# An attention and expert-layer block on eight cores: the narrow query units written out in another order, key turns one step later, the first output projection moved

## The chip, the cores and the metric

The kernel runs on all 8 cores of one Trainium2 chip. Each core has the engines TensorE (PE, with its weight loads shown apart as PEld), VectorE (DVE), ScalarE (ACT), GpSimd (POOL) and SyncE (SP), and 16 DMA engines. The metric is the device time in microseconds of the slowest core. Every engine has its own program and runs it strictly in the order written; between engines there are only semaphores, so an instruction whose semaphore is not there yet holds everything behind it on its engine.

## The reference, cut to what matters

```python
x = x + attn(layernorm(x))          # x: [2, 4096, 2048]
x = x + ffn(layernorm(x))

# attn: 16 heads, 4 key heads, 32 "semantic" + 32 rotated "geometric" columns per head
remote = T - 1024                    # 3072 keys, averaged in blocks of 64 -> 48 pooled keys
k2 = concat([k[:remote].reshape(48, 64).mean, k[remote:]])
scores = (q_sem @ k_sem2 + q_geo @ k_geo2) / sqrt(32) * exp(logit_scale)
scores = where(k_pos <= pos, scores, -1e9)
out = softmax(scores) @ v2 ; return out @ Wo

# ffn
y = relu(h @ up_w)**2 @ down_w + (h @ expert_weight) * sum(top2(h @ gate_w))
return layernorm(y) * gamma + beta
```

A core takes one of the two sequences and eight query tiles of 128 rows, numbered 0 to 7 in order of position. A query before position 3072 sees pooled keys alone. Those are tiles 0 to 5: the narrow units, with 49, 16, 24, 32, 40 and 48 key columns per head. Tiles 6 and 7 also see local keys: the wide units, one per tile and head, 32 of them.

## The kernel before, in words

**Token stage.** Thirty-two token tiles are loaded and normalized (DVE or ACT), transposed or pooled on PE (`token_groups`) and copied out of PSUM by ACT. Between the groups PE makes key and value products (`project` with wkvb, one local tile at a time, at the step in `KVSTEP`) and query products of tiles 0 to 5 (`QFIRST`). A local key tile is copied out by ACT (L1269, L1271), rotated by POOL (four instructions, L442 to L447), and then turned: PE transposes it (`turn`, L656) and ACT copies it to KT2 (`turned`, L1209). `ktstep` (L309) says at which step it is turned; `b7` is the common list of key and query turns, and PE and ACT run their turns at the head of a step, or from its second group on where a step has two. The last step is 34 (PPSTEP), where PE also makes the pooled products (L759 to L770).

**Narrow stage, the one that is changed.** For a narrow unit u PE makes 16 small score products into PSUM banks 0 and 1 (`narrow_scores`, L674); DVE takes the mask's minimum (L1044), a row maximum (L1049) and subtracts it (L1051); ACT takes the exponential (L1288); DVE sums (L1063), inverts (L1065) and scales (L1067); PE transposes the probabilities in two groups into banks 4 and 5 (`narrow_transposes`, L686), ACT copies them (L1302), PE multiplies by the values into banks 6 and 7 (`narrow_values`, L703), ACT copies the result to OTv (L1309). There is one set of banks for each of these, so `narrow_scores(u)` waits for the minimum of unit u-1 (s_na), the transposes of u for the copies of u-1 (s_nte) and the values of u for the output copies of u-1 (s_no). Into this stage fall the query products of tiles 6 and 7 (`late_queries`, 16 products of 512 columns each, L632). DVE copies each out with a scale (`queries`, L980), POOL rotates a tile once both its halves are there (`query_rope`), PE turns it in two groups (L663, entries NB7 to NB7+3 of b7) and ACT copies them (L1213).

The order is written as one loop `for a in range(9)` on PE, one on ACT, and `for a in range(7)` on DVE: scores of unit a, transposes of a-2, values of a-3. The late product (7,0) comes after the transposes of unit 0, (7,1) after the values of unit 1. DVE runs `queries` of the late products at the head of rounds 1, 3 and 5, ahead of the minimum of units 1, 3 and 5. `wide_scores(0)` and `(1)` come in rounds 6 and 7.

**Wide stage.** After the narrow stage PE waits for all narrow copies (s_nte 12, s_no 12) and for the output weights wov (d_wo, 4 MB, issued by POOL at L489 once the pooled products are done), and then runs 35 rounds. A round holds scores, transposes and values of wide units and one quarter of an output projection (`output_projection(tt, seg, bank)`, eight products of 512 columns, L553). DVE adds each to x (`residual`, L943 and L946). The projection of tile 0, quarter 0, goes to bank 6 in round 0, quarter 1 to bank 7 in round 1.

**Behind it** stand the expert products (L607) and eight groups of the large layer (L894, L914), which are nearly all PE. All their transfers are issued on semaphores of the stages before them, none on a clock time.

## Time and profile before

| what | us |
|---|---|
| median of the runs (1418.58 to 1419.83) | 1419.16 |
| the profiled execution, its own time | 1427.91 |
| span of its slowest core (core 0) | 1426.4 |
| spans of the other cores | 1414.4 to 1422.4 |
| PE busy in the span | 1295.9 |
| DVE, ACT, POOL busy | 499.1, 324.2, 234.7 |

In the profiled execution the narrow stage lies between 209.3 us, where the pooled products end, and 258.2 us, where the first output projection starts. The wide stage ends near 395 us, the expert products near 520, and the large layer near 1370. A row of the timeline reads: start, duration, engine, line, operation, what it writes and reads, count, and in brackets how long the engine sat idle ahead of it and what ended that.

### The profile page before, as it was taken

To read this page: it belongs to the slowest core of one execution; us is meant where nothing else is said; L and a number is where in the kernel's file an instruction comes from. 1 tells how busy PE (TensorE), PEld (TensorE's weight loads), DVE (VectorE), ACT (ScalarE), POOL (GpSimd) and SP (SyncE) were. 2 spreads that over 40 slices of the span, in tenths; PEclk is the share of its full clock that TensorE was granted. 3 is DMA by queue.
4 is the path that set the end of the run, shared out by engine and by line. 5 is a ranking of instruction groups with operands and counts; after the bars stand their busy time and mean duration, and the time that the engine had idled before them with its cause. 6 is when DMAs were issued, how large, how long until landed. Compare 5 with 4: busy or idle time off the path is not lost.

```text
span 1426.4 us, 19469 instructions; the slowest of 8 cores (1414.4 to 1426.4 us)
## 1 busy us (share of the span) xinstructions
PE 1295.9 (91%) x7209; PEld 610.5 (43%) x7209; DVE 499.1 (35%) x861; ACT 324.2 (23%) x606; POOL 234.7 (16%) x193
## 2 busy tenths in 40 slices
PE   1259986999899899999999999999999999999997
PEld 1125543344544344444444444444444444444443
DVE  6549827688620000330240231131142142001445
ACT  4448843545621111001001001100100100111211
POOL 1014422154430000000000000000000000000563
PEclk9999998899799999999999999999999999999999
DMA  9999509678669829209309408506705804832234
GB/s 235 254 224 261 179 9 183 132 216 184 145 108 163 129 33 169 35 9 172 57 0 154 82 1 131 106 1 108 129 1 86 138 14 64 156 62 119 89 126 170
DMA packets 73771, 165.14 MB, mean 116 GB/s; under 512 B 34512, under 2 KB 45392, under 8 KB 65360
## 3 DMA queue, kind: packets, MB, share of 16 engines
q0 software_dynamic: 31696, 86.72, 38.0%
q1 hardware_dynamic: 41984, 77.18, 17.6%
q8 instruction: 60, 0.98, 0.3%
q14 instruction: 31, 0.25, 0.1%
HBM read 226.49 MB, written 16.78 MB: 171 GB/s over the span
## 4 chain that ended last, share of the span: by engine, by line
PE 78%; DMA 9%; DVE 5%; issue 4%; ACT 2%; POOL 1%; DVEq 0%; ACTq 0%; SPq 0%; POOLq 0%
PE PSA L914 30%; PE PSA L894 29%; PE PSA L607 6%; PE PSA L632 5%; DMA arena<-xb 3%; PE PSA L553 2%; DMA arena<-we 2%; DMA arena<-wu 2%; DMA arena<-wq 2%; PE PSA L770 1%; DVE arena L1077 1%; PE PSA L596 1%; DVE arena L943 1%; DVE arena L933 1%; DVE stat L927 1%
## 5 line engine op out<-in xcount | busy, mean ns | idle before, releaser
L894 PE MATMUL PSA<-arena 128*128 128x512 bf16 x2048 | 444.1, 379 | 2.3 <-ACT arena L1200 1.1
L914 PE MATMUL PSA<-arena 128*128 128x512 bf16 x1952 | 428.6, 379 | 3.6 <-DVE arena L1112 3.6
L894 PEld LDWEIGHTS PSA<-arena 128*128 128x128 bf16 x2048 | 199.8, 98 | 245.6 <-issue 5.5
L914 PEld LDWEIGHTS PSA<-arena 128*128 128x128 bf16 x1952 | 190.9, 98 | 235.0 <-issue 6.4
L1124 DVE TENSOR_TENSOR arena<-PSA,arena 128x512 f32<-128x512 f32 x224 | 155.0, 692 | 252.0 <-PE PSA L914 252.0
L1344 ACT ACTIVATE arena<-PSA 128x1024 bf16<-128x1024 f32 x61 | 62.4, 1023 | 698.7 <-PE PSA L894 698.7
L1112 DVE TENSOR_TENSOR arena<-arena 128x1024 bf16<-128x1024 bf16 x61 | 42.2, 692 | 486.7 <-ACT arena L1344 486.7
L632 PE MATMUL PSA<-arena 128*128 128x512 bf16 x384 | 104.1, 403 | 17.2 <-DMA arena<-wq 15.1
L607 PE MATMUL PSA<-arena 128*128 128x512 bf16 x512 | 113.9, 385 | 3.7 <-DMA arena<-we 3.7
L531 POOL DMA_DIRECT2D arena<-wu x59 | 31.3, 530 | 376.0 <-PE PSA L894 376.0
L927 DVE BATCH_NORM_STATS2 stat<-arena 128x6 f32<-128x512 f32 x128 | 78.9, 680 | 27.5 <-DMA arena<-xb 27.4
L607 PEld LDWEIGHTS PSA<-arena 128*128 128x128 bf16 x512 | 50.4, 99 | 65.7 <-issue 7.7
L525 POOL DMA_DIRECT2D arena<-wd x7 | 6.2, 890 | 394.5 <-PE PSA L914 333.6
L553 PE MATMUL PSA<-arena 128*128 128x512 bf16 x256 | 66.2, 408 | 1.6 <-ACT arena L1309 1.6
L632 PEld LDWEIGHTS PSA<-arena 128*128 128x128 bf16 x384 | 34.8, 103 | 48.8 <-issue 26.6
L619 PE MATMUL PSA<-misc,arena 128*128 128x66 bf16 x384 | 26.1, 213 | 29.1 <-DMA misc<-pool 18.5
L502 POOL TENSOR_TENSOR arena<-arena 128x2048 f32<-128x2048 f32 x8 | 36.2, 4526 | 82.4 <-DVE arena L933 82.4
L625 PE MATMUL PSA<-identb,arena 128*128 128x128 bf16 x224 | 23.1, 237 | 29.3 <-ACT arena L1256 29.2
L1172 ACT ACTIVATE stat<-stat 128x1 f32<-128x1 f32 x48 | 14.5, 302 | 135.4 <-DVE stat L1145 89.6
L536 POOL TENSOR_TENSOR arena<-arena 128x2048 f32<-128x2048 f32 x7 | 31.6, 4510 | 80.7 <-ACT arena L1355 80.7
L1200 ACT ACTIVATE arena<-PSA,stat 128x512 f32<-128x512 f32 x32 | 22.0, 687 | 94.7 <-PE PSA L607 94.7
L1256 ACT CAST arena<-PSA 128x330 bf16<-128x330 f32 (+1 forms) x72 | 37.0, 591 | 20.4 <-PE PSA L619 20.4
(130 smaller groups left out, 881.9 us busy)
## 6 DMA issues: line engine op xcount, KB each, us to landing
arena<-xb SPq DMA_DIRECT2D x40, 1024.0 KB, 9.9
arena<-wu POOLq DMA_DIRECT2D x64, 512.0 KB, 13.3
arena<-wd POOLq DMA_DIRECT2D x8, 4096.0 KB, 30.9
arena<-we POOLq DMA_DIRECT2D x4, 2048.0 KB, 27.0
x1sp<-arena SPq DMA_DIRECT2D x8, 1024.0 KB, 4.3
arena<-x1sp SPq DMA_DIRECT2D x8, 1024.0 KB, 6.9
out<-arena SPq DMA_DIRECT2D x7, 1024.0 KB, 4.8
arena<-wq POOLq DMA_DIRECT2D x8, 512.0 KB, 15.4
```

What stands on the lines that cost most here:

```text
L502: e.tensor_tensor(out=xqt[tt % 3], in0=xqt[tt % 3], in1=betv, op=ALU.add).then_inc(s_x1b)
L536: e.tensor_tensor(out=yv[:, tt, :], in0=yv[:, tt, :], in1=gamv, op=ALU.mult).then_inc(s_yg)
L553: op = e.matmul(pv(512 * bank, 512), OTv[:, k, 128 * tt:128 * (tt + 1)], wov[:, k, 512 * seg:512 * (seg + 1)], start=(k == 0), stop=(k == 7))
L607: op = e.matmul(pv(512 * (i % 4), 512), xn2Tv[:, k, 128 * tt:128 * (tt + 1)], web[c % 2][:, k, :], start=(k == 0), stop=(k == KD - 1))
L632: op = e.matmul(pv(512 * bank, 512), xnT[xslot(t)][:, k, :], w[:, k, cols], start=(k == 0), stop=(k == KD - 1))
L894: op = e.matmul(pv(512 * pb, 512), wub[m % NWU][:, k, :], xn2Tv[:, k, 512 * seg:512 * (seg + 1)], start=(k == 0), stop=(k == KD - 1))
L914: op = e.matmul(pv(512 * (4 + c), 512), hblk(8 * p + k)[:, 128 * tt:128 * (tt + 1)], wdb[p % 2][:, k, 512 * c:512 * (c + 1)], start=(p == ...
L927: e.bn_stats(col(bn + 6 * s, 6), part(s)).then_inc(s_bn)
L1112: e.tensor_tensor(out=hblk(m), in0=hblk(m), in1=hblk(m), op=ALU.mult).then_inc(s_hs)
L1124: e.tensor_tensor(out=yv[:, tt, cs], in0=pv(512 * (4 + c), 512), in1=yv[:, tt, cs], op=ALU.add).then_inc(s_y)
L1256: e.copy(out=XP[:, k0:k0 + n, :, 2 * ORDER[t]:2 * ORDER[t] + 2], in_=pv(512 * (G % 4), KINDS * n).rearrange("p (k n c) -> p k n c", k=n, c ...
L1344: e.activation(out=hblk(m), in_=pv(1024 * (m % 2), 1024), func=AF.Relu).then_inc(s_h)
```

## The change

Three things change. `ktstep` turns a local key tile three steps after its product instead of two, but not later than step 34. The narrow loops of PE and ACT are written out in another order, and on DVE the copies of the late products (7,0) and (7,1) come at the end of rounds 3 and 5. The first quarter of the first output projection leaves round 0 of the wide stage and stands in the narrow stage ahead of the last value products, in bank 2. The sets of instructions are the same. The diff:

```diff
--- before.py
+++ after.py
@@ -314,7 +314,7 @@
         QFIRST = {0: 11, 4: 13, 8: 15, 12: 17, 16: 20, 20: 24}
         LATE = OWN[6:]
         qstep = lambda t, seg: QFIRST[t] + seg
-        ktstep = lambda t: KVSTEP[t] + 2
+        ktstep = lambda t: min(KVSTEP[t] + 3, PPSTEP)
         SWSTEP, PPSTEP = 31, 34
         NSTEP = PPSTEP + 1
 
@@ -776,43 +776,47 @@
             e.wait_ge(s_ks, HKV)
             e.wait_ge(s_vp, 1)
             e.wait_ge(s_kp, 2 + HKV)
-            for a in range(6 + 3):
-                if a < 6:
-                    narrow_scores(a)
-                if a == 0:
-                    late_queries(6, 1)
-                if a == 1:
-                    e.wait_ge(s_v, LKEY)
-                    e.wait_ge(d_em, 16)
-                    for m in range(LKEY):
-                        e.matmul(pv(3072, 256, 0, PKEY), ematb[:, 64:128], V2v[:, m, :], start=(m == 0), stop=False)
-                    e.matmul(pv(3072, 256, 0, PKEY), ematb[0:NPOOL, 0:64], V2v[0:NPOOL, 8, :],
-                             start=False, stop=True).then_inc(s_vm)
-                if a == 5:
-                    turn(NB7)
-                if 0 <= a - 2 < 6:
-                    if a == 2:
-                        e.wait_ge(s_qf, 12)
-                    narrow_transposes(a - 2)
-                if a == 2:
-                    late_queries(7, 0)
-                if a == 7:
-                    wide_scores(1)
-                if 0 <= a - 3 < 6:
-                    narrow_values(a - 3)
-                if a == 4:
-                    late_queries(7, 1)
-                if a == 5:
-                    turn(NB7 + 1)
-                if a == 6:
-                    e.wait_ge(s_na, 6)
-                    e.wait_ge(s_b7e, NB7 + 2)
-                    e.wait_ge(d_wm, 16)
-                    wide_scores(0)
-
+            narrow_scores(0)
+            late_queries(6, 1)
+            narrow_scores(1)
+            e.wait_ge(s_v, LKEY)
+            e.wait_ge(d_em, 16)
+            for m in range(LKEY):
+                e.matmul(pv(3072, 256, 0, PKEY), ematb[:, 64:128], V2v[:, m, :], start=(m == 0), stop=False)
+            e.matmul(pv(3072, 256, 0, PKEY), ematb[0:NPOOL, 0:64], V2v[0:NPOOL, 8, :],
+                     start=False, stop=True).then_inc(s_vm)
+            narrow_scores(2)
+            e.wait_ge(s_qf, 12)
+            narrow_transposes(0)
+            narrow_scores(3)
+            late_queries(7, 0)
+            narrow_transposes(1)
+            narrow_values(0)
+            narrow_scores(4)
+            narrow_transposes(2)
+            narrow_values(1)
+            narrow_scores(5)
+            e.wait_ge(s_qf, 15)
+            turn(NB7)
+            late_queries(7, 1)
+            narrow_transposes(3)
+            narrow_values(2)
+            turn(NB7 + 1)
+            e.wait_ge(s_na, 6)
+            e.wait_ge(s_b7e, NB7 + 2)
+            e.wait_ge(d_wm, 16)
+            wide_scores(0)
+            narrow_transposes(4)
+            narrow_values(3)
+            narrow_transposes(5)
+            wide_scores(1)
+            narrow_values(4)
+            e.wait_ge(d_wo, 16)
+            e.wait_ge(s_no, 2)
+            output_projection(0, 0, 2)
+            narrow_values(5)
             e.wait_ge(s_nte, 12)
             e.wait_ge(s_no, 12)
-            e.wait_ge(d_wo, 16)
             e.wait_ge(s_wgh, 1)
             e.wait_ge(s_wgl, 1)
             for a in range(NWS):
@@ -831,7 +835,7 @@
                     e.wait_ge(s_wov, (a - 3) // 2)
                     gate(gt)
                 tt, seg = side(a, 0)
-                if tt is not None:
+                if tt is not None and a >= 1:
                     if tt == 6 and seg == 0:
                         e.wait_ge(s_wov, 8)
                     if a >= 2:
@@ -1033,8 +1037,8 @@
                                       ).then_inc(s_kp)
 
             for a in range(6 + 1):
-                if a in (1, 3, 5):
-                    queries(*((6, 1), (7, 0), (7, 1))[a // 2], (2, 3, 2)[a // 2])
+                if a == 1:
+                    queries(6, 1, 2)
                 if a < 6:
                     u = a
                     nx = col(84 + 16 * (u % 2), 16)
@@ -1066,6 +1070,10 @@
                     e.wait_ge(s_nr, u + 1)
                     e.tensor_tensor(out=P, in0=P, in1=rec.unsqueeze(2).broadcast_to([128, H, nk(u)]),
                                     op=ALU.mult).then_inc(s_nn)
+                if a == 3:
+                    queries(7, 0, 3)
+                if a == 5:
+                    queries(7, 1, 2)
 
             for a in range(NWS):
                 if a < NW:
@@ -1096,7 +1104,7 @@
                 if seg == 1:
                     second_norm(tt)
                 if a == 1:
-                    residual(0, 0, 6)
+                    residual(0, 0, 2)
                 tt, seg = side(a, 0)
                 if tt is not None and a >= 1:
                     residual(tt, seg, 6 + seg % 2)
@@ -1279,37 +1287,53 @@
             e.wait_ge(d_wg, 16)
             e.copy(out=wgh[:], in_=wgf[:]).then_inc(s_wgh)
             e.wait_ge(s_pz, 3)
-            for a in range(6 + 3):
-                if a < 6:
-                    u = a
-                    e.wait_ge(s_nb, u + 1)
-                    if u >= 3:
-                        e.wait_ge(s_nt, 2 * (u - 1))
-                    e.activation(out=PN[u][:, :, 0:nk(u)], in_=sN[u], func=AF.Exp).then_inc(s_np)
-                if a == 1:
-                    e.wait_ge(s_vm, 1)
-                    for p0 in (0, 64):
-                        e.activation(out=V2v[p0:p0 + 64, 8, :], in_=pv(3072, 256, 0, 64), func=AF.Copy,
-                                     scale=vsc[0:64, :]).then_inc(s_vme)
-                if a == 5:
-                    turned(NB7)
-                if 0 <= a - 2 < 6:
-                    u = a - 2
-                    for g in range(2):
-                        e.wait_ge(s_nt, 2 * u + g + 1)
-                        if u >= 2 and g == 0:
-                            e.wait_ge(s_nv, u - 1)
-                        e.copy(out=PTN[u % 2][:, 4 * g:4 * g + 4, :], in_=pv(512 * (4 + g), 512)).then_inc(s_nte)
-                if a == 8:
-                    wide_exp(0)
-                if 0 <= a - 3 < 6:
-                    u = a - 3
-                    e.wait_ge(s_nv, u + 1)
-                    for par in range(2):
-                        e.copy(out=OTv.rearrange("p (b a) c -> p a b c", a=2)[:, par, :, 128 * u:128 * u + 128],
-                               in_=pv(512 * (6 + par), 512).rearrange("p (b c) -> p b c", b=4)).then_inc(s_no)
-                if a == 5:
-                    turned(NB7 + 1)
+            def narrow_exp(u):
+
+                e.wait_ge(s_nb, u + 1)
+                if u >= 3:
+                    e.wait_ge(s_nt, 2 * (u - 1))
+                e.activation(out=PN[u][:, :, 0:nk(u)], in_=sN[u], func=AF.Exp).then_inc(s_np)
+
+            def narrow_turned(u):
+
+                for g in range(2):
+                    e.wait_ge(s_nt, 2 * u + g + 1)
+                    if u >= 2 and g == 0:
+                        e.wait_ge(s_nv, u - 1)
+                    e.copy(out=PTN[u % 2][:, 4 * g:4 * g + 4, :], in_=pv(512 * (4 + g), 512)).then_inc(s_nte)
+
+            def narrow_out(u):
+
+                e.wait_ge(s_nv, u + 1)
+                for par in range(2):
+                    e.copy(out=OTv.rearrange("p (b a) c -> p a b c", a=2)[:, par, :, 128 * u:128 * u + 128],
+                           in_=pv(512 * (6 + par), 512).rearrange("p (b c) -> p b c", b=4)).then_inc(s_no)
+
+            narrow_exp(0)
+            narrow_exp(1)
+            e.wait_ge(s_vm, 1)
+            for p0 in (0, 64):
+                e.activation(out=V2v[p0:p0 + 64, 8, :], in_=pv(3072, 256, 0, 64), func=AF.Copy,
+                             scale=vsc[0:64, :]).then_inc(s_vme)
+            narrow_turned(0)
+            narrow_exp(2)
+            narrow_turned(1)
+            narrow_exp(3)
+            narrow_out(0)
+            narrow_turned(2)
+            narrow_exp(4)
+            narrow_out(1)
+            turned(NB7)
+            narrow_turned(3)
+            narrow_exp(5)
+            narrow_out(2)
+            turned(NB7 + 1)
+            narrow_turned(4)
+            narrow_out(3)
+            narrow_turned(5)
+            narrow_out(4)
+            wide_exp(0)
+            narrow_out(5)
             for a in range(NWS):
                 tt, seg = side(a, 4)
                 if seg == 0:
```

## Rows read from the trace of the kernel before

**Rows 1.** Stretches: length, busy us per engine (instructions), granted clock, DMA share, GB/s.
```profile
223.30:237.00 13.70, 9.80 (x88) 4.76 (x88) 8.45 (x16) 4.05 (x8) 0.20 (x1) 0.75 1.03 192
237.00:248.00 11.00, 6.22 (x57) 2.90 (x54) 7.51 (x11) 4.25 (x8) 4.14 (x4) 0.81 1.04 199
248.00:258.20 10.20, 6.90 (x50) 3.13 (x51) 4.38 (x11) 8.56 (x18) 0.00 (x0) 0.50 1.08 239
...
264.50:395.00 130.50, 122.07 (x1111) 61.36 (x1111) 99.81 (x242) 69.53 (x171) 59.92 (x14) 0.91 0.65 163
```

**Rows 2.** Timeline of PE in the narrow stage and behind it.
```profile
223.34 1.01 PE L686 MATMUL PSA<-identb,arena 128*128 128x128 bf16 x8 [4.24 <-DVE arena L1067]
224.14 6.09 PE L632 MATMUL PSA<-arena 128*128 128x512 bf16 x16
...
235.02 0.82 PE L686 MATMUL PSA<-identb,arena 128*128 128x128 bf16 x8 [2.81 <-ACT arena L1302]
...
237.01 4.78 PE L632 MATMUL PSA<-arena 128*128 128x512 bf16 x16
...
247.99 0.58 PE L663 MATMUL PSA<-identb,arena 128*128 128x128 bf16 x4 [4.78 <-ACT arena L1213]
...
250.43 0.59 PE L716 MATMUL PSA<-arena 64*128 64x512 bf16 x1
...
251.64 1.03 PE L686 MATMUL PSA<-identb,arena 128*128 128x128 bf16 x8
...
255.92 0.65 PE L703 MATMUL PSA<-arena 64*64 64x256 bf16 x8 [1.33 <-ACT arena L1309]
258.21 3.57 PE L553 MATMUL PSA<-arena 128*128 128x512 bf16 x8 [1.65 <-ACT arena L1309]
...
262.01 2.52 PE L553 MATMUL PSA<-arena 128*128 128x512 bf16 x8
264.46 0.39 PE L716 MATMUL PSA<-arena 64*128 64x512 bf16 x1
```

**Rows 3.** Timeline of DVE in the narrow stage.
```profile
223.11 0.55 DVE L1044 TENSOR_TENSOR arena<-PSA,nmk 128x384 f32<-128x384 f32 x1
...
230.40 0.69 DVE L980 TENSOR_TENSOR arena<-PSA,sv 128x512 bf16<-128x512 f32 x1 [4.21 <-PE PSA L632]
...
234.68 0.82 DVE L1044 TENSOR_TENSOR arena<-PSA,nmk 128x640 f32<-128x640 f32 x1
...
241.96 0.69 DVE L980 TENSOR_TENSOR arena<-PSA,sv 128x512 bf16<-128x512 f32 x1 [2.87 <-PE PSA L632]
...
244.68 1.60 DVE L1051 TENSOR_TENSOR arena<-arena,stat 128x768 f32<-128x768 f32 x1
```

**Rows 4.** Timeline of ACT in the narrow stage.
```profile
246.42 0.84 ACT L1288 ACTIVATE arena<-arena 128x768 bf16<-128x768 f32 x1 [6.26 <-DVE arena L1051]
247.17 0.57 ACT L1213 CAST arena<-PSA 128x512 bf16<-128x512 f32 x1
...
254.70 1.07 ACT L1309 CAST arena<-PSA 128x512 bf16<-128x512 f32 x2 [1.23 <-PE PSA L703]
```

**Rows 5.** Timeline of POOL: the issue of the output weights.
```profile
212.01 0.88 POOL L489 DMA_DIRECT2D arena<-wo  x1
```

**Rows 6.** DMA issues of the narrow stage: KB each, us from issue to landing.
```profile
arena<-wo POOLq DMA_DIRECT2D x1, 4096.0 KB, 34.9
...
arena<-we POOLq DMA_DIRECT2D x1, 2048.0 KB, 42.8
```

**Rows 7.** Waits of PE in the token stage: total us, times, longest.
```profile
PE PSA L656 <- POOL arena L447: 6.1, 4, 2.4
```

**Rows 8.** Timeline of PE, step 32 of the token stage.
```profile
187.53 0.27 PE L656 MATMUL PSA<-identb,arena 128*128 128x128 bf16 x2 [2.36 <-POOL arena L447]
...
189.94 0.48 PE L619 MATMUL PSA<-misc,arena 128*128 128x66 bf16 x5
```

**Rows 9.** Timeline of ACT, tile 29 in step 31.
```profile
188.77 1.46 ACT L1256 CAST arena<-PSA 128x396 bf16<-128x396 f32 x3
```

## The prediction

> **What bounds the kernel now.** I looked first at the stretches, then at the chain that ended last, and last at the timelines of the four engines between 190 and 275 us of core 0. Behind 264.5 us PE is nearly always busy: 122.07 of 130.50 us up to 395 [rows 1], and then the expert products and the large layer, which are PE alone. The narrow stage ahead of it is another matter. PE is busy for 9.80 of 13.70, 6.22 of 11.00 and 6.90 of 10.20 us, at granted clocks of 0.75, 0.81 and 0.50, and no other engine is full either [rows 1]. That is a stage bound by a chain from engine to engine, so its order of work sets its length, and what it loses is lost to the end, since nothing behind it waits for a transfer with a start of its own.
>
> Where the chain is slow can be read off. DVE stands idle for 4.21 us until the late product (7,0) ends, because its copy L980 was written ahead of the minimum of unit 3; and 2.87 us for (7,1), ahead of unit 5 [rows 3]. While it stands, `narrow_scores` and the exponentials have nothing: ACT sits idle 6.26 us ahead of the exponential of unit 5 [rows 4]. Then PE waits for ACT: 2.81 us, and 4.78 us for the copy of the first turn of tile 6, which ACT has behind that exponential [rows 2]. At the end comes a serial tail: values 5 starts at 255.92 after 1.33 us of waiting, its copy (1.07 us) follows, and 1.65 us of idle stand ahead of the first output projection at 258.21. That takes 3.57 us, some 0.446 each for eight, so 1.2 GHz of the two levels 1.2 and 2.4; the next takes 2.52 [rows 2]. Durations that stand below without a row are of the same timelines, of the same kind of instruction. I use one mark for all that follows: the start of wide_scores(2), 264.46 [rows 2].
>
> **Part 1, the key turns.** PE waited 6.1 us in four places for POOL's rotation of a key tile [rows 7]. The turn in step 34 is not moved (the new rule is capped there). The longest of those that are moved is 2.36 us in step 32, at 187.53 [rows 8]; two others, in steps 21 and 30, are smaller. A wait gone isn't time won: at step 32 the next thing late is a PSUM bank. The second group of that step (189.94, rows 8) needs ACT's first copy of tile 29, in a row that starts at 188.77 with three copies in 1.46 us, so 0.49 each [rows 9]: free at 189.26 and used at about 189.4. That is 0.55 us won. ACT also stops waiting a little for PE in step 30, and gets one more key copy in step 31, which nearly cancel. The turn put into step 33 lies beside POOL's rotation of the last key tile. I take 0.6 us; between -0.3 (the copy moved into step 33 stands ahead of tile 31's copies) and 1.5.
>
> **Part 2, the narrow order, up to the late product (7,0).** Until 223.34 the order is the same on all engines, and with it the 4.24 us of idle ahead of transposes 0 [rows 2]. Then scores 3 (16 small products, 0.37) go ahead of (7,0), which ends at 224.14 + 6.09 + 0.4 = 230.7. DVE no longer stands behind it: the minimum of unit 2 starts at 223.11 [rows 3], its other two passes and the norm of unit 1 end by 226.2, and unit 3 follows at 226.2 instead of 231.0. By 229.9 DVE has the whole of unit 3's three passes and the norm of unit 2, and waits 1.0 us for (7,0).
>
> **Up to the late product (7,1).** Transposes 1 (0.6) start at 230.7, values 0 (0.4) and scores 4 end at 232.1, transposes 2 at 232.9. ACT copies transposes 1 until 232.1, exponential 3, and the output of unit 0 until 233.7, and values 1 needs that bank: 233.8 to 234.4. Scores 5 end at 234.75, the turn takes 0.4, so (7,1) starts at 235.2 against 237.01 before. For its length I take 4.78 again [rows 2], as PE comes out of short gaps as it did there (bounds 3.6, which is 16 at full clock, and 6.8 at half). It ends at 240.0. DVE meanwhile: unit 4 at 232.2 (against 234.68), three passes of 0.9, norm 3, then unit 5 at 236.6, its last pass done at 239.6, norm 4 until 241.6, the copy of (7,1) until 242.2. Nothing on DVE waits for PE for more than 0.7 us.
>
> **The end of the stage.** Here ACT is in front. Its transposed copies of unit 3 are written ahead of exponential 5, so that waits for (7,1): copies 240.4 to 241.35, exponential 5 (0.75) to 242.1, output 2 to 243.1, the second turn's copy (0.57, rows 4) to 243.6. PE has done transposes 3, values 2 and the turn by 241.5 and waits 2.2 us, less than half of the 4.78 that it waited for such a copy before. Then, at half clock: wide_scores(0) 243.7 to 245.0 (1.21 us from 250.43 to 251.64), transposes 4 (1.03) to 246.1, values 3 (0.65) to 246.7, transposes 5, held by ACT's copies of unit 4, to 247.7, wide_scores(1) to 249.0, values 4 to 249.6 [rows 2]. DVE has unit 5's norm by 244.6 to 245.3 and is out of the way.
>
> Now the moved projection: 249.6 to 253.2 with 3.57. Values 5 to 253.8; its copy and the issue (254.70 row: 1.07, and 0.4) give 255.3 for the start of the wide rounds, against 258.21 [rows 2, 4]. There only the turn and the projection of quarter 1 remain: 0.43 and 2.31, mark at 258.1. That is 6.4 us won: 3.0 by the order, and 3.4 because a projection that stood behind the serial tail now stands beside ACT's output copies. Bounds: all at half clock, 3.6 for the second projection too, gives 259.5 (5.0 won); (7,1) at full speed, both projections at 1.9 and the small work at full clock gives 254.0 (10.4 won).
>
> **Two prices by a neighbour.** The pass of DVE on unit 5 took 1.60 us while POOL rotated tile 7, where its size gives 0.82 * 768 / 640 = 0.98 [rows 3]. In the new order that rotation lies beside unit 5's norm instead, so 0.6 us leaves the pass and perhaps 0.7 comes onto the norm; the norm ends at 244.6 and transposes 5 come to it at 246.7, so the sum stays. The Trainium skill (SBUF — State Buffer, section SBUF: two separate sides) says that a DVE instruction with two SBUF inputs and a GpSimd one that reads SBUF take a pair of ports as an exclusive lock, one waiting the other out. By that rule the whole length of a POOL instruction could fall on each of the norm's three, some 3 us against 2.1 of slack, and 0.9 less would be won; this row, with 0.6 us on one pass beside four POOL instructions, speaks for the smaller price.
>
> The output weights are the other one. Issued at 212.01 and 34.9 us to landing, they are there at 246.9 (247.8 from the issue's end) [rows 5, 6]. Before, they had 10 us to spare; now PE wants them at 249.6, with 1.8 to 2.7 us to spare. The loads of x for tiles 1 and 2 start 2 us sooner beside them. I take no wait.
>
> **The sum.** 6.4 + 0.6 = 7.0 us. The profiled execution of 1427.91 (1426.4 span and 1.5 around it) would be 1420.9. The runs stand 8.75 us below it, and the narrow stage is a chain of instruction durations, which doesn't change with that, so I take the same 7.0 from the median: 1419.16 - 7.0 = 1412.2.
>
> **Rivals.** *The first: the clock comes back sooner than in my sum.* PE has fewer long gaps from 223 on. For it: the late product (7,0) ended at full speed after 5 us of work, though it started after 4.24 us of idle. Against: 248 to 258.2 stood at 0.50 all through [rows 1]. With 3 us more won, 1409.
>
> *The second: the output weights take the place of the wait.* PE is in order, so values 5, its copy and all wide rounds stand behind d_wo. The other 2 MB transfer in that stage took 42.8 us [rows 6]; if the weights took that, they land at 255.7, and then 3.6 + 0.6 + 1.5 + 0.4 + 2.3 to 3.6 give a mark at 264.1 to 265.4: within 0.9 us of before, so with part 1 about 1419. For it: 1.8 us to spare is little. Against: the same weights, with the same neighbours, took 34.9.
>
> *The third, slower: the wide rounds start cold.* The last 1.5 us of idle stand now ahead of the rounds, with no projection in between to fill them, and each round is PE-bound. A round took 3.1 us at full clock (mean granted 0.91 up to 395, rows 1); at 1.2 GHz its eight columns of projection and its scores would cost about 2.5 us more. It decides from three further rounds at half clock; with five it takes 12.5, and the time is 1424.7. Against: PE was idle more, and nearer to that point, before, and the second projection was at speed again halfway.
>
> *The fourth: the chain isn't what I read*, for instance a coupling of ACT's strict order that I placed too early (exponential 5 and the second turn both hang on one late product): each such turn costs 2 to 3 us, two of them leave about 2 won, 1417.
>
> **How the numbers follow.** My forecast, 1409.8 to 1414.5 by its own bounds, has 0.60; the first rival 0.17, the second 0.06, the third 0.07, the fourth 0.10. What a measurement here can tell from no change is 0.2%, 2.8 us. Faster by more than that: forecast and first rival, and half of the fourth, with a little off for what I don't see: 0.84. Same: second and half of the fourth, 0.09. Slower 0.07. For 8 in 10 the range reaches from 1408.0, most of the first rival, to 1416.5, into the fourth.
>
> **What would show it.** Right: DVE's idle ahead of the two L980 copies of tile 7 at 1.0 us or less instead of 4.21 and 2.87; scores 3 ahead of (7,0); the wait of PE for the second turn's copy at 2 us; the first projection starting 38 to 41 us after the end of the pooled products without a DMA as releaser; the mark 50 us or less after it, where it was 55; PE's turn waits for POOL down from four to two. Wrong: a DMA wait ahead of L553; granted clock below 0.85 between the mark and the end of the wide stage; the narrow stage shorter but the start of the expert products unmoved, which would mean that the wide rounds hang on something that I took to be relative.

## The result and the profile after

The changed kernel takes 1412.39 us (median of five, 1411.09 to 1415.91) against 1419.16 (1418.58 to 1420.04): ratio 0.9955, 95% interval 0.9944 to 0.9966, so 6.8 us or 0.45% faster. The same kernel in another session gave 0.9958 (0.9945 to 0.9970). Some executions of every kernel, the one before too, take some per cent longer with half of the cores at a lower clock; all times and ratios below leave these out, and each ratio is taken against the kernel before in the same session.

Core 2 is the slowest core of its profiled execution (span 1411.8; the others 1398.1 to 1408.8). This is its PE in the narrow stage; the pooled products end at 204.3, where it was 209.3 on core 0 before.

```profile
218.47 1.01 PE L686 MATMUL PSA<-identb,arena 128*128 128x128 bf16 x8 [4.23 <-DVE arena L1071]
219.41 0.40 PE L674 MATMUL PSA<-arena 64*128 64x32 bf16 x16
219.74 5.40 PE L632 MATMUL PSA<-arena 128*128 128x512 bf16 x16
...
229.09 3.62 PE L632 MATMUL PSA<-arena 128*128 128x512 bf16 x16
...
236.59 0.37 PE L716 MATMUL PSA<-arena 64*128 64x512 bf16 x1 [2.76 <-ACT arena L1221]
...
240.97 0.42 PE L703 MATMUL PSA<-arena 64*64 64x256 bf16 x8
244.70 3.57 PE L553 MATMUL PSA<-arena 128*128 128x512 bf16 x8 [3.31 <-DMA arena<-wo]
248.20 0.65 PE L703 MATMUL PSA<-arena 64*64 64x256 bf16 x8
250.61 0.59 PE L663 MATMUL PSA<-identb,arena 128*128 128x128 bf16 x4 [1.76 <-ACT arena L1309]
250.99 3.43 PE L553 MATMUL PSA<-arena 128*128 128x512 bf16 x8
254.35 0.39 PE L716 MATMUL PSA<-arena 64*128 64x512 bf16 x1
```

Scores of unit 3 (L674) now stand ahead of the late product, which [rows 2] had behind transposes 0. The two late products take 5.40 and 3.62 us for 6.09 and 4.78. The waits of 2.81 and 4.78 us for ACT are gone; one of 2.76 us ahead of wide_scores(0) is left, and one of 1.11 us ahead of values 1. Then comes a line that has no counterpart before: the projection has waited 3.31 us for the output weights, and takes its eight products at half clock (3.57). The mark, wide_scores(2), is at 254.35, which is 50.0 us after the pooled products (counted from the end of the last of them, here 204.35), where it was 55.3.

DVE in the same stretch, the counterpart of [rows 3], no longer stands behind PE:

```profile
225.32 0.69 DVE L984 TENSOR_TENSOR arena<-PSA,sv 128x512 bf16<-128x512 f32 x1 [0.34 <-PE PSA L632]
...
235.76 0.68 DVE L984 TENSOR_TENSOR arena<-PSA,sv 128x512 bf16<-128x512 f32 x1
236.37 0.94 DVE L1067 TENSOR_REDUCE stat<-arena 128x16 f32<-128x768 bf16 x1
237.41 0.25 DVE L1069 RECIPROCAL stat<-stat 128x16 f32<-128x16 f32 x1
237.77 1.00 DVE L1071 TENSOR_TENSOR arena<-arena,stat 128x768 bf16<-128x768 bf16 x1
```

It waits 0.34 us and not at all for the two products, where it waited 4.21 and 2.87. The rotation of tile 7 on POOL lies beside the last three of these instructions, and they take 0.94, 0.25 and 1.00. The same multiply with POOL idle took 0.96 before, so DVE pays next to nothing now. POOL pays: its second multiply (L445), which started 0.32 us behind DVE's, took 1.70 us, where the instruction of the same size behind it took 1.15.

```profile
236.66 1.29 POOL L442 TENSOR_TENSOR arena<-arena,misc 128x256 bf16<-128x256 bf16 x2 [18.03 <-DVE arena L984]
238.09 1.70 POOL L445 TENSOR_TENSOR arena<-arena,misc 128x512 bf16<-128x512 bf16 x1
239.94 1.15 POOL L447 TENSOR_TENSOR arena<-arena 128x512 bf16<-128x512 bf16 x1
```

POOL paid as much before. These are its rows on core 0 of the kernel before, beside DVE's pass of 1.60 us at 244.68 [rows 3]:

```profile
244.30 1.16 POOL L445 TENSOR_TENSOR arena<-arena,misc 128x512 bf16<-128x512 bf16 x1
245.61 1.69 POOL L447 TENSOR_TENSOR arena<-arena 128x512 bf16<-128x512 bf16 x1
```

The stretches that answer to [rows 1] (same columns):

```profile
218.40:232.00 13.60, 12.31 (x122) 6.49 (x123) 11.51 (x21) 7.30 (x14) 0.24 (x1) 0.82 1.01 196
232.00:243.00 11.00, 6.63 (x62) 3.42 (x59) 7.66 (x13) 7.79 (x15) 4.14 (x4) 0.84 1.03 223
243.00:254.30 11.30, 7.84 (x28) 2.69 (x28) 1.90 (x5) 2.74 (x7) 0.00 (x0) 0.55 1.10 208
254.30:385.00 130.70, 122.08 (x1106) 61.03 (x1106) 99.86 (x242) 69.53 (x171) 59.92 (x14) 0.90 0.66 167
```

PE is busy for 12.31 of the first 13.60 us, where it was 9.80 of 13.70. The 130.7 us behind the mark are what they were, 122.08 busy at 0.90: nothing was given back in the wide stage.

**The eight cores are not alike.** On cores 0, 2, 3, 4 and 7 the projection waits 2.08 to 3.64 us for the weights; on 1, 5 and 6 it does not. Core 6 from the same execution:

```profile
239.10 2.41 PE L553 MATMUL PSA<-arena 128*128 128x512 bf16 x8
241.44 0.42 PE L703 MATMUL PSA<-arena 64*64 64x256 bf16 x8
243.62 0.38 PE L663 MATMUL PSA<-identb,arena 128*128 128x128 bf16 x4 [1.76 <-ACT arena L1309]
243.84 1.89 PE L553 MATMUL PSA<-arena 128*128 128x512 bf16 x8
245.66 0.39 PE L716 MATMUL PSA<-arena 64*128 64x512 bf16 x1
```

Its projection starts 37.1 us after its pooled products, in 2.41, and the next takes 1.89: mark at 43.6. Between the marks of the two cores lie 6.4 us, and 3.3 us of standing, 1.2 us more on the first projection and 1.5 us more on the second make 6.0 of them. The slowest core sets the time, and that is one of those that waited.

How much of the slower projections belongs to the wait shows over more cores. Seven profiles have the new order with the moved projection (this one and six below), so 56 cores. On all 13 that waited for the weights (1.48 to 4.52 us) the projection behind the wait took 3.17 to 3.57 us. But 12 of the other 43 also took 2.9 us or more, with no wait ahead. The second projection was slow on 4 of the 13 (all in this profile) and on 6 of the 43, so its 1.5 us can't be put down to the wait.

| kernel | mark after the pooled products, mean of 8 cores (range) | time, ratio to before (95%) |
|---|---|---|
| before | 55.2 (53.8 to 55.8) | 1 |
| turns only | 54.7 (53.7 to 55.6) | 0.9978 (0.9941 to 1.0015) |
| move only | 54.1 (53.7 to 55.6) | 1.0009 (0.9996 to 1.0021) |
| order only | 47.7 (46.7 to 48.3) | 0.9959 (0.9944 to 0.9973) |
| order and turns, no move | 47.0 (46.2 to 48.2) | 0.9933 (0.9913 to 0.9952) |
| changed | 47.4 (43.3 to 50.1) | 0.9955 (0.9944 to 0.9966) |
| changed, second profile | 45.8 (42.9 to 48.9) | 0.9958 (0.9945 to 0.9970) |
| expert weights later | 45.8 (43.0 to 48.5) | 0.9957 (0.9941 to 0.9973) |
| output weights split | 44.4 (43.1 to 46.5) | 0.9938 (0.9922 to 0.9953) |
| loads of x later | 43.8 (43.2 to 45.4) | 0.9927 (0.9909 to 0.9944) |
| loads of x later, split | 45.0 (43.3 to 46.8) | 0.9935 (0.9923 to 0.9948) |
| loads of x later, copy sooner | 43.7 (43.1 to 45.2) | 0.9921 (0.9907 to 0.9934) |

The mark is the sharper measure: it leaves out when a core comes to the pooled products (a mean of 207.1 us in the profile of before, 203.3 to 205.3 in all others, those with the old turns too) and what it does behind the mark (means of 1153.5 to 1156.9). The spans of the two profiled executions are 14.6 us apart, and more than half of that is this scatter, not the change.

### The profile page after: what moved, and what is told of

Its sections match the earlier page's. It is cut to its first block, busy times and chain, and to the rows that moved or that the text cites. A ratio compares the mean times of both kernels' runs of the same rounds, so it can differ in the third digit from the quotient of the medians.

```text
span 1411.8 us, 19471 instructions; the slowest of 8 cores (1398.1 to 1411.8 us)
## 1 busy us (share of the span) xinstructions
PE 1290.7 (91%) x7209; PEld 609.7 (43%) x7209; DVE 498.6 (35%) x861; ACT 324.1 (23%) x606; POOL 233.9 (17%) x193
## 3 DMA queue, kind: packets, MB, share of 16 engines
q1 hardware_dynamic: 41984, 77.18, 17.5%
## 4 chain that ended last, share of the span: by engine, by line
PE 78%; DMA 12%; DVE 3%; issue 3%; ACT 2%; POOL 2%; DVEq 0%; ACTq 0%; SPq 0%; POOLq 0%
PE PSA L918 30%; PE PSA L898 29%; PE PSA L607 6%; PE PSA L632 5%; DMA arena<-xb 3%; PE PSA L553 3%; DMA arena<-wo 3%; DMA arena<-we 2%; DMA arena<-wu 2%; DMA arena<-wq 2%; PE PSA L625 1%; PE PSA L770 1%; DVE arena L1085 1%; POOL arena L502 1%; DVE arena L937 1%
## 5 line engine op out<-in xcount | busy, mean ns | idle before, releaser
L531 POOL DMA_DIRECT2D arena<-wu x59 | 31.3, 530 | 374.5 <-PE PSA L898 374.5
L553 PE MATMUL PSA<-arena 128*128 128x512 bf16 x256 | 68.2, 417 | 3.3 <-DMA arena<-wo 3.3
L619 PE MATMUL PSA<-misc,arena 128*128 128x66 bf16 x384 | 26.2, 213 | 31.8 <-DMA misc<-pool 19.1
L1180 ACT ACTIVATE stat<-stat 128x1 f32<-128x1 f32 x48 | 14.6, 303 | 137.3 <-DVE stat L1153 89.6
L1264 ACT CAST arena<-PSA 128x330 bf16<-128x330 f32 (+1 forms) x72 | 36.9, 591 | 17.6 <-PE PSA L619 17.5
```

Source lines behind the costliest of these rows:

```text
L553: op = e.matmul(pv(512 * bank, 512), OTv[:, k, 128 * tt:128 * (tt + 1)], wov[:, k, 512 * seg:512 * (seg + 1)], start=(k == 0), stop=(k == 7))
L1264: e.copy(out=XP[:, k0:k0 + n, :, 2 * ORDER[t]:2 * ORDER[t] + 2], in_=pv(512 * (G % 4), KINDS * n).rearrange("p (k n c) -> p k n c", k=n, c ...
```

## The experiments

### Which of the three parts carries it

**Turns only.**

```diff
-        ktstep = lambda t: KVSTEP[t] + 2
+        ktstep = lambda t: min(KVSTEP[t] + 3, PPSTEP)
```

> The kernel before with the new turn rule alone (each key tile turned one step later, capped at the last step). Theory A (the bank behind the wait is next late, as forecast): 0.6 us won, between -0.3 and 1.5; the wait of PE for POOL at step 32 is gone and a wait for ACT's copy of tile 29 stands in its place. Rival: the cores of the changed kernel entered the pooled products 3.7 us sooner (mean start 192.8 against 196.5) because of the turns; then this run is 3.5 us faster than before. Theory A says that these 3 us were there already at the first query product (85.8 against 88.8), ahead of any turn.

Measured: 1418.92 us, ratio 0.9978 with an interval that holds no change and 8 us alike, so the time alone decides nothing. The first query product starts at 84.6 to 88.5 us in this profile and at 84.7 to 88.2 in that of order only, which has the old turns, so the early start isn't made by the turns, and the rival is out.

What the turns are worth shows from the last query turn to the first pooled product. It takes 18.9 us on the mean of the 32 cores in the four profiles with the old turns (18.7 to 19.1), and 18.2 here. But this profile is one of the better ones: over all nine with the new turns, 72 cores, the mean is 18.6. These cores fall into three groups, and the granted clock of the stretch tells them apart without an exception:

| turns | granted clock in the stretch | cores | length, us |
|---|---|---|---|
| old | 0.91 | 32 | 18.7 to 19.1 |
| new | 0.99 to 1.00 | 32 | 17.5 to 17.7 |
| new | 0.91 | 29 | 18.9 to 19.3 |
| new | 0.83 | 11 | 20.1 to 20.2 |

PE's idle time in the stretch is the same with either rule, 5.7 to 6.4 us: the wait for POOL went, and one about as long for ACT came. So at an equal clock (0.91) nothing is won. The 0.3 us of the mean come from the 32 cores that keep the full clock behind that wait for ACT, less what the others lose. These are six products on core 2 and core 1 of the changed kernel, at half clock and at full:

```profile
185.99 2.75 PE L632 MATMUL PSA<-arena 128*128 128x512 bf16 x6
```

```profile
184.96 1.46 PE L632 MATMUL PSA<-arena 128*128 128x512 bf16 x6
```

Theory A's 0.6 us is near the 0.7 of this profile, but its reason doesn't hold. What decides which core keeps the clock stays open.

**Move only.**

```diff
+                if a == 8:
+                    e.wait_ge(d_wo, 16)
+                    e.wait_ge(s_no, 2)
+                    output_projection(0, 0, 2)
                 if 0 <= a - 3 < 6:
                     narrow_values(a - 3)
```

> The kernel before in its old order and with its old turns; only the first quarter of the first output projection stands ahead of the last narrow value products, in bank 2. Theory A: values 5 then start behind the projection, at 258.2 instead of 255.9 in the times of the profile of before, so 0 to 1.4 us are won. Rival B: 3.4 us are won. The transfer of the output weights has landed 7 to 10 us ahead, so no wait for it is expected under either.

Measured: ratio 1.0009 (0.9996 to 1.0021), mark 1.1 us sooner on the mean. Rival B is out. Core 0:

```profile
249.43 0.65 PE L703 MATMUL PSA<-arena 64*64 64x256 bf16 x8
250.01 3.34 PE L553 MATMUL PSA<-arena 128*128 128x512 bf16 x8
253.28 0.42 PE L703 MATMUL PSA<-arena 64*64 64x256 bf16 x8
255.56 0.38 PE L663 MATMUL PSA<-identb,arena 128*128 128x128 bf16 x4 [1.86 <-ACT arena L1313]
255.78 3.03 PE L553 MATMUL PSA<-arena 128*128 128x512 bf16 x8
```

The reader sees the exchange: the projection fills the 1.33 us that PE waited ahead of values 5 [rows 2], pushes values 5 back by the rest of its 3.34, and the wait for its copy (1.86) stands behind it as before.

**Order only** (the new loops of PE, ACT and DVE, with the projection in round 0 and `KVSTEP[t] + 2`).

> The kernel before with the new narrow order alone: old turn rule, the first output projection stays in round 0 of the wide stage. Theory A (the order frees DVE from the late products and carries most of the gain): mark (start of wide_scores(2)) some 46 to 48 us after the end of the pooled products, against 53.6 to 55.8 before; 7 to 9 us faster than before. Rival B (half of the gain is the move of the projection, as the sum on record had it, 3.0 by the order and 3.4 by the move): 3 us faster than before, mark at 52.

Measured: 1413.35 us, ratio 0.9959, 5.8 us; mark 47.7, which is 7.5 us sooner. Theory A by the mark, and clearly not B; its 7 to 9 us of time were too many by one or more. PE's order and the later copies of DVE were changed together in this run, so what each gives is not shown.

**Order and turns, no move.**

```diff
-            e.wait_ge(d_wo, 16)
-            e.wait_ge(s_no, 2)
-            output_projection(0, 0, 2)
             narrow_values(5)
             e.wait_ge(s_nte, 12)
             e.wait_ge(s_no, 12)
+            e.wait_ge(d_wo, 16)
...
-                if tt is not None and a >= 1:
+                if tt is not None:
...
-                    residual(0, 0, 2)
+                    residual(0, 0, 6)
```

> The changed kernel with the first output projection put back into round 0 of the wide stage (bank 6); new turns and new order stay. Theory A (in the changed kernel the moved projection waits 2.1 to 3.6 us for the output weights on five of eight cores, at 39.0 to 40.4 us after the pooled products, and holds values 5 and the tail behind it): without the move the tail runs while the weights land, mark at 46 to 48 us after the pooled products on every core instead of 48.3 to 50.0, and the time is 1 to 3 us below that of the changed kernel, about 1410. Rival B (the move is worth 3.4 us): 3.4 us above it, about 1416.

Measured: 1410.35 us, ratio 0.9933, marks at 46.2 to 48.2. Theory A: taking the move out is no loss but, by the ratios, a gain of some 3 us (the two intervals overlap at their ends). The reason is in the ranges of the marks: with the move, cores without a wait are 3 us ahead of these on the mean, and cores with one are 2 us behind, and the time is set by the latter.

### Why the weights are late

**The changed kernel again**, in the same session as the next three.

> The changed kernel once more, beside the kernels that it is compared with. 1411 to 1413.5 us; cores that wait for the output weights ahead of the moved projection have their mark (start of wide_scores(2)) 48 to 50 us after the end of the pooled products, the others 43 to 45.5.

Measured: 1412.88 us. Four cores wait 2.37 to 4.52 us, with marks at 47.5 to 48.9; four don't, at 42.9 to 43.6. It isn't the same cores as in the first profile.

**The expert weights issued later.**

```diff
-            e.dma_start(out=web[0], ...).then_inc(d_we[0], 16)
             query_rope(7)
+            e.dma_start(out=web[0], ...).then_inc(d_we[0], 16)
```

> The changed kernel with POOL's issue of the first expert weights (2 MB, wanted near 385 us) put behind the rotation of tile 7 instead of ahead of it, so that the output weights have the DMA engines to themselves but for one load of x. Theory A (the output weights take the place of the wait, and they are late because the expert weights share the engines from 10 us after their issue on): they land less than 30 us after their issue, no core waits for them, projection at 37 to 38 us after the pooled products at 2.3 to 3.5, mark at 43 to 45.5 on all eight cores, 5 to 6 us below the changed kernel, 1406 to 1407.5. Rival B (the landing is set by the queue itself or by what the neighbouring cores move, not by this transfer): landing at 35 to 37 again and the same time as the changed kernel.

Measured: 1412.66 us, ratio 0.9957. My theory fell. The output weights land after 30.4 to 37.6 us, as in the changed kernel, and four cores wait 1.48 to 3.70 us: rival B by the landing and by the time. What changed is the other transfer alone. Core 2, issues of the narrow stage:

```profile
arena<-wo POOLq DMA_DIRECT2D x1, 4096.0 KB, 37.3
arena<-xb SPq DMA_DIRECT2D x3, 1024.0 KB, 12.4
arena<-we POOLq DMA_DIRECT2D x1, 2048.0 KB, 21.8
```

The 2 MB that took 42.8 us in [rows 6] spent them mostly behind the 4 MB of the same queue: issued later it needs 21.8, and where it was issued before it took nothing from the 4 MB ahead of it. The Trainium skill (DMA: Bandwidth & Descriptors, section Two DMAs through the same engine are not ordered) has it that descriptors of one queue on one DMA engine start in order, though they overlap; the traces agree: on core 2, with 37.3 us for the 4 MB in both kernels, the 2 MB took 42.5 us in the changed one and 21.8 here.

**The same in the kernel before.**

> The kernel before with the same later issue of the expert weights and nothing else. Theory A: the output weights had 10 us to spare there, so the time is that of before within 1 us and the mark stays at 53.6 to 55.8. Rival: the DMA load beside the narrow stage slows its instructions or its POOL work, and then this kernel is 2 us or more faster than before, and part of what the later issue gives the changed kernel isn't the wait.

Measured: 1419.65 us, ratio 1.0015 (0.9994 to 1.0036), marks 53.8 to 55.7. No effect where nobody waits, as theory A had it.

**The loads of x later.**

```diff
             for tt in range(3):
                 e.wait_ge(s_q, (14, 16, 16)[tt])
+                if tt == 1:
+                    e.wait_ge(d_wo, 16)
                 e.dma_start(out=xqt[tt], ...)
```

This theory came out of the timelines of SyncE. Its three loads of x are issued between 217.29 and 242.7 before, and in the changed kernel (core 2) between these:

```profile
212.43 21.16 SPq L392 DMA_DIRECT2D arena<-xb  x3
```

The last ends 29.3 us after the pooled products, where it was 33.4, since both hang on the late product (7,1), which now ends sooner. Before, 2 MB of x ran beside the last 5 us of the output weights, now (core 2) beside the last 11.

> The changed kernel, but SyncE issues the loads of x for tiles 1 and 2 (2 MB, wanted by DVE some 10 us behind the mark) only when the output weights have landed. Theory A (in the new order these two loads start 29 us after the pooled products instead of 33, beside the end of the output weights, and make them late on the core of each neighbouring pair that issues second: 36 to 38 us against 33 to 35 before): landing at 30 to 35 us on all cores, a wait of at most 1 us ahead of the moved projection, mark 43 to 46 us after the pooled products, 4 to 5 us below the changed kernel, about 1408. Rival B (the landing is set by the two neighbours' output weights alone): landing at 36 to 38 on the second core of each pair again, same time as the changed kernel, about 1412.5.

Measured: ratio 0.9927 (0.9909 to 0.9944), 1409.6 to 1410.2 us in three runs, where 1408 was expected. The weights land after 31.0 to 33.9 us on all eight cores, nobody waits, projections start at 36.8 to 37.8 after the pooled products, marks are at 43.2 to 45.4. Core 7, the slowest, issues and PE:

```profile
arena<-wo POOLq DMA_DIRECT2D x1, 4096.0 KB, 32.2
arena<-xb SPq DMA_DIRECT2D x3, 1024.0 KB, 12.9
```

```profile
242.37 0.65 PE L705 MATMUL PSA<-arena 64*64 64x256 bf16 x8
242.95 3.43 PE L555 MATMUL PSA<-arena 128*128 128x512 bf16 x8
246.32 0.42 PE L705 MATMUL PSA<-arena 64*64 64x256 bf16 x8
248.49 0.38 PE L665 MATMUL PSA<-identb,arena 128*128 128x128 bf16 x4 [1.76 <-ACT arena L1311]
248.71 1.89 PE L555 MATMUL PSA<-arena 128*128 128x512 bf16 x8
```

Theory A: two transfers of another queue, moved forward by the change itself, made the weights late. That is the DMA side of a faster stage. The Trainium skill (DMA: Bandwidth & Descriptors, section Issuing engines are not separate DMA queues) says that transfers issued from different engines share the 16 DMA engines and interleave; the traces agree: on the cores of each pair that issue their weights second, 36 to 38 us with the loads beside the last 11 us of the weights, 33.7 to 34.9 with the loads beside the last 5 (the kernel before), and 33.5 to 33.9 without.

**The output weights split.**

```diff
-            e.dma_start(out=wov, ...).then_inc(d_wo, 16)
+            e.dma_start(out=wov[:, :, 0:512], ...).then_inc(d_wo, 16)
+            e.dma_start(out=wov[:, :, 512:2048], ...).then_inc(d_wo2, 16)
...
+            e.wait_ge(d_wo2, 16)
             e.wait_ge(s_wgh, 1)
```

> The changed kernel with the output weights in two transfers, the 512 columns of quarter 0 first with a semaphore of their own, the other 1536 columns next, waited for at the head of the wide rounds. Theory A: the moved projection needs only the first transfer and doesn't wait; the second is then in question near 41 us after the pooled products, and lands about there: mark at 43.5 to 47, 2 to 5 us below the changed kernel. Rival B (rows of 2 KB and 6 KB instead of 8 KB make the transfers slower as a whole): the wait only moves to the head of the rounds, same time as the changed kernel.

Measured: 1409.69 us, ratio 0.9938. The first quarter lands after 8.3 to 13.9 us, the rest after 31.3 to 38.1, the projection in the narrow stage waits on no core, and two cores wait 2.4 and 2.9 us at the head of the rounds. Mark 44.4 on the mean. Theory A.

**Both.**

> The same later loads of x, and the output weights in two transfers with the columns of quarter 0 first (as in the run with the split). Theory A: neither the projection nor the head of the wide rounds waits, mark at 43 to 45 on all eight cores, 0 to 1.5 us below the later loads alone and 1 to 3 us below the split alone, 1406.5 to 1408.5. Rival B: 1409.7 as the split alone.

Measured: 1410.33 us, ratio 0.9935. No better than either, so theory A missed: marks of 43 to 45 on all cores and up to 1.5 us below the later loads were expected. With nobody waiting for weights in the loads-later kernel, the split has nothing left to take away. The marks at 46.3 to 46.8 on four cores go with two projections of 2.9 to 3.5 us each, half clock for most of them and no wait ahead, which I can't trace to an instruction.

**The second turn's copy sooner**, with the later loads of x.

```diff
             narrow_exp(5)
+            turned(NB7 + 1)
             narrow_out(2)
-            turned(NB7 + 1)
```

> The later loads of x in the changed kernel, and on ACT the copy of the second turn of tile 6 ahead of the output copies of unit 2. In the changed kernel PE waits 2.8 us for that copy ahead of wide_scores(0). Theory A (that wait is on the path): it shrinks by one pair of copies, 0.9 us, and the time falls by 0.5 to 1 us against the later loads alone. Rival B: the output copies of unit 2 are then late for values 3 and hold the same path, so nothing is won.

Measured: 1408.56 us, ratio 0.9921 (0.9907 to 0.9934), the fastest of all and not told apart from the later loads alone (0.9927). On core 0:

```profile
233.93 0.37 PE L718 MATMUL PSA<-arena 64*128 64x512 bf16 x1 [1.78 <-ACT arena L1223]
...
237.35 1.01 PE L688 MATMUL PSA<-identb,arena 128*128 128x128 bf16 x8 [1.05 <-DVE arena L1073]
```

The wait fell from 2.76 to 1.78, as expected, and 1.05 us of waiting for DVE's norm of unit 5 came up three instructions later. Mean mark 43.7 against 43.8: nearly rival B, though the wait that ate the gain was DVE's, not the output copies'.

### What stays open

In 50 of 52 neighbouring pairs (cores 0 and 1, 2 and 3, and so on, in all thirteen profiles; issues counted from each core's own start) the core that issued its output weights second had the longer transfer, in the changed kernel 37.6 against 30.9 and 37.2 against 32.0; in the two exceptions the issues were 0.1 us apart or less. Of two cores that are not such neighbours the later one had the longer transfer in 228 of 312 cases, so the order within the pair tells more. The Trainium skill (Trainium Kernel Development and Optimization, section NeuronCore Architecture) lists 24 GiB of HBM for each pair of cores, a memory that the two share, which would fit; no run here parted the neighbours, so that is argued and not shown.

## Why the prediction came out, and where it was wrong

1. **What bounds the kernel**: held. The narrow stage was a chain, its loss went to the end, and nothing behind it took it back.
2. **Part 1**, 0.6 us: 0.3 us on the mean of nine profiles, and not by the reason given. PE waits once for POOL's rotation instead of four times (I had said two), but longer for ACT: in step 32, at the bank that I had named as next, it waits 2.69 us, more than the 2.36 us of the wait that went. I had expected to come out 0.55 us ahead there. These are rows of core 2 (a wait: total, times, longest; then the timeline):

```profile
PE PSA L656 <- POOL arena L447: 1.7, 1, 1.7
```

```profile
184.54 0.31 PE L619 MATMUL PSA<-misc,arena 128*128 128x66 bf16 x5 [2.69 <-ACT arena L1264]
```

3. **The order up to (7,0)**: held in kind. DVE's idle of 4.21 and 2.87 became 0.34 and none. (7,0) took 5.40 instead of 6.09.
4. **(7,1), the term that was mis-sized**: I took 4.78 again, "as PE comes out of short gaps as it did there"; it took 3.62, full clock, the lower bound that I gave. With that, the shorter (7,0) and values 1, PE stood before the moved projection 37.0 us after the pooled products and not 40.3.
5. **"I take no wait" for the output weights: the step that failed.** The 1.8 to 2.7 us to spare were all gone by point 4: PE came 3.3 us earlier than in my sum. With a transfer of 34.9 us as before, the weights would have been there 37.7 us after the pooled products (2.8 to the issue, then 34.9), and PE would have waited 0.7 us on core 2. The transfer itself took 37.3 there, and that is the larger part of the wait of 3.31. I named the two loads of x that start sooner, and gave them no price. On the second core of each pair they cost 3 to 4 us, against 33.5 to 33.9 without them. So the second rival happened in part, on five cores of eight, with a landing of 36 to 38 us where its own price was for 42.8, and my own first sign of being wrong, a DMA wait ahead of L553, is in the profile.
6. **Two errors, one sum.** 3.3 us won too much ahead of the wait and 3.3 us of wait put the projection at 40.3 after the pooled products on core 2, where I had 40.3. The median of 1412.39 beside 1412.2 owes much to that luck. Two figures of the forecast don't follow from its own text either: 10.4 us won would be 1408.8 and not 1409.8, and 0.60, 0.17 and half of 0.10 add up to 0.82 for "faster", not 0.84.
7. **3.0 by the order and 3.4 by the move: wrong.** I booked everything that the projection left behind as a gain of the move, though values 5 and its copy go behind it. Alone it gives 1.1 us of mark and no time; the order alone gives 7.5 us of mark, 5.8 of time; and in the changed kernel taking it out won some 2 to 3 (1410.35 against 1412.39 and 1412.88).
8. **The third rival**, rounds that start cold: didn't happen. Behind the mark the granted clock was 0.90 against 0.91. Its mechanism shows in small: the projection behind a wait took 3.2 to 3.6 us on all 13 cores that waited, where 31 of the 43 others took 1.9 to 2.6.
9. **The price of POOL's rotation** on the norm, 0.7 us: it didn't come. DVE's multiply took 1.00 us against 0.96 before, so the 0.6 us of the pass went and nothing came back. POOL's own price stayed: 1.70 us beside 1.15 now, 1.69 beside 1.16 before. The Trainium skill (SBUF — State Buffer, section SBUF: two separate sides) says that whichever of the two starts first has the ports for its whole instruction. Four overlaps agree: the later starter was longer by 0.64 us for 0.78 of overlap (DVE at 244.68 behind POOL, before), by 0.53 for 0.67 (POOL at 245.61 behind DVE, before), by 0.04 for 0.18 (DVE at 237.77 behind POOL's L442, now) and by 0.55 for 0.68 (POOL at 238.09 behind DVE, now). That is each time the whole overlap less some 0.13 us. I had weighed the rule as a price of DVE's alone.

## What to carry to other kernels

When a stage gets shorter, list every transfer that is issued or wanted in it and move both ends on the time line: the wanted ones lose their reserve, and the issued ones come forward and take the engines from them. A copy that waits for a long product belongs behind the work that doesn't need it, in an engine that runs in order. Ahead of moving a piece into a gap, ask what it pushes back: here 3.3 us went into a gap of 1.3. And a wait that is gone isn't time won until the total idle time of the stretch has shrunk.

## What the hardware showed that I had not expected

- A second transfer put into the same queue 10 us behind a 4 MB one did not slow it: 30.4 to 37.6 us with it moved away, 30.9 to 38.3 in the two profiles with it there. Two loads from another queue did: 31.0 to 33.9 without them.
- A wait of PE ahead of a projection costs again in the projection behind it, by the granted clock: 3.17 to 3.57 us on all 13 cores that waited. Half clock also came without such a wait, on 12 cores of 43.
- With the same instructions and as much idle time, a stretch of the token stage took 17.6, 19.1 or 20.1 us on different cores of one kernel, at a granted clock of 1.00, 0.91 or 0.83.
- Of two neighbouring cores, the one that issues the same transfer second has the longer one (50 of 52 pairs); why is not shown.
